# The causal mask of the score banks: added by VectorE while it takes the maximum, in one instruction per head

## The edit

The mask becomes 128 x 512, zero except for the triangle in its last 128 columns. The mask matmul goes; the scoring matmuls close the bank themselves. VectorE runs one `tensor_tensor_reduce` per head: it adds the last `width` columns of the mask to the head's scores, writes the sum as bf16 to one of two scratch rows, and leaves the maximum. 88 instructions on VectorE become 128, and the semaphore counts heads and not banks. The small buffers of the fp4 weight preparation move into the scratch space.

```diff
-        identb, mask_qk = (sb(name, [P, P], BF16) for name in ("identb", "mask_qk"))
+        identb, mask_qk = sb("identb", [P, P], BF16), sb("mask_qk", [P, SEQ], BF16)
+        a_masked = sb("a_masked", [P, 2, SEQ], BF16)
...
-                pool.wait_ge(a_max_done, MAXES * (gi + 1))
+                pool.wait_ge(a_max_done, NT * HG * (gi + 1))
...
-                dve.tensor_reduce(a_mx[:, g % 2, t, first:first + heads],
-                                  bank("a_max", n, sl)[:, 0:heads * width].rearrange("p (h w) -> p h w", w=width), AX.X,
-                                  ALU.max).then_inc(a_max_done, 1)
+                if gi == 0 and sl == 0:
+                    dve.wait_ge(masks_done, 3)
+                    dve.wait_ge(w4["chain"], W4_STEPS)
+                for k in range(heads):
+                    done = heads_through(n, sl) - heads + k
+                    if done >= 2:
+                        dve.wait_ge(a_max_done, done - 1)
+                    dve.tensor_tensor_reduce(a_masked[:, done % 2, 0:width], bank("a_max", n, sl)[:, k * width:(k + 1) * width],
+                                             mask_qk[:, SEQ - width:SEQ], 1.0, LOWEST, ALU.add, ALU.max,
+                                             a_mx[:, g % 2, t, first + k:first + k + 1]).then_inc(a_max_done, 1)
...
-                dst, width = take("a_max", n, sl, a_max_done, NG * MAXES * n + sl + 1), (t + 1) * P
+                dst, width = take("a_max", n, sl, a_max_done, heads_through(n, sl)), (t + 1) * P
                 for k in range(heads):
                     h = g * HG + first + k
-                    pe.matmul(dst[:, k * width:(k + 1) * width], qs[n][0:MROW, h, t * P:(t + 1) * P],
-                              ks[n][0:MROW, h, 0:width], start=(k == 0), stop=False)
-                last = pe.matmul(dst[:, 0:heads * width].rearrange("p (h w) -> p h w", w=width)[:, :, t * P:width],
-                                 identb[:, :], mask_qk[:, :].unsqueeze(1).broadcast_to([P, heads, P]),
-                                 start=False, stop=True)
+                    last = pe.matmul(dst[:, k * width:(k + 1) * width], qs[n][0:MROW, h, t * P:(t + 1) * P],
+                                     ks[n][0:MROW, h, 0:width], start=(k == 0), stop=(k == heads - 1))
                 last.then_inc(a_max_pe, 1)
```

More of the change, by code:

```diff
@@ L36 @@
 MASKED = -1e30
+LOWEST = -3e38
 MINUS_ONES = 0xBF80BF80
@@ L380, in attention_layers, with heads_through @@
         w4 = fp4_weight_buffers(ctx, nc, used, [a_pt[name][i][:, :, :].rearrange("p j t -> p (j t)")[:, 0:COLS]
-                                                for name, i in (("A", 0), ("A", 1), ("B", 0))])
+                                                for name, i in (("A", 0), ("A", 1), ("B", 0))],
+                                a_masked[:, :, :].rearrange("p i t -> p (i t)").bitcast(F32))
+        def heads_through(n, sl):
+            g = NG * n + sl // MAXES
+            return NT * HG * g + sum(heads for _, _, heads in MAX_SLOTS[:sl % MAXES + 1])
         def xcols(n, tile=0, tiles=1):
@@ L483, in later_constants @@
                 pool.wait_ge(masks_done, 1)
-                pool.affine_select(out=mask_qk[:, :], in_=mask_qk[:, :], compare_op=ALU.is_ge, fill=MASKED, base=0,
+                triangle = mask_qk[:, SEQ - P:SEQ]
+                pool.affine_select(out=triangle, in_=triangle, compare_op=ALU.is_ge, fill=MASKED, base=0,
                                    pattern=[[-1, P]], channel_multiplier=1).then_inc(masks_done, 1)
@@ L1016, in a_maxima @@
                     pe.wait_ge(stacked[n][STACK_OF[g]], STACK_DMAS * 16 * stack_use("a", n))
-                if n == 0 and sl == 0:
-                    pe.wait_ge(masks_done, 3)
-                dst, width = take("a_max", n, sl, a_max_done, NG * MAXES * n + sl + 1), (t + 1) * P
+                dst, width = take("a_max", n, sl, a_max_done, heads_through(n, sl)), (t + 1) * P
                 for k in range(heads):
                     h = g * HG + first + k
-                    pe.matmul(dst[:, k * width:(k + 1) * width], qs[n][0:MROW, h, t * P:(t + 1) * P],
-                              ks[n][0:MROW, h, 0:width], start=(k == 0), stop=False)
-                last = pe.matmul(dst[:, 0:heads * width].rearrange("p (h w) -> p h w", w=width)[:, :, t * P:width],
-                                 identb[:, :], mask_qk[:, :].unsqueeze(1).broadcast_to([P, heads, P]),
-                                 start=False, stop=True)
+                    last = pe.matmul(dst[:, k * width:(k + 1) * width], qs[n][0:MROW, h, t * P:(t + 1) * P],
+                                     ks[n][0:MROW, h, 0:width], start=(k == 0), stop=(k == heads - 1))
                 last.then_inc(a_max_pe, 1)
@@ L1197, in _, with fp4_weight_buffers @@
                     a_project_out(n)
-def fp4_weight_buffers(ctx, nc, used, space):
-    def sb(name, shape):
-        return ctx.enter_context(nc.sbuf_tensor(f"w4_{name}", shape, F32))
+def fp4_weight_buffers(ctx, nc, used, space, small):
+    count = COLS // QB
     w4 = dict(zip(("raw", "y", "magic"), space))
-    w4 |= {name: sb(name, [P, COLS // QB, 1]) for name in ("amax", "scale", "inv")}
+    w4 |= {name: small[:, i * count:(i + 1) * count].unsqueeze(2) for i, name in enumerate(("amax", "scale", "inv"))}
     for name in ("zeroed", "loaded", "chain", "turned", "copied"):
```

## The program it belongs to

```python
scores = einsum('bqhd,bkhd->bhqk', q, k) * d ** (-0.5)
scores = where(mask, -inf, scores)          # mask: key after query
attn = softmax(scores, axis=-1)
ctx = einsum('bhqk,bkhd->bqhd', attn, v)
```

## The kernel as it stood

| what | value |
|---|---|
| time, median of 3 runs | 502.55 us (501.8 to 503.43) |
| the profiled execution's own time | 500.97 us |
| its span, slowest core | 499.2 us (all cores 496.4 to 499.2) |
| TensorE matmul busy | 366.8 us, 73% |
| VectorE busy | 404.3 us, 81% |
| ScalarE busy | 317.0 us, 64% |
| GpSimd busy | 168.8 us, 34% |
| mean granted TensorE clock, the slowest core | 0.88 |

### Its profile

The page is one execution under the profiler, slowest core; times in us unless marked ns, Lnnn a source line. Parts: engine busy times, 40 slices in busy tenths (PEclk is TensorE's granted clock), DMA queues, the critical chain, the costliest instruction groups (busy, mean ns, idle before and its releaser), DMA issues. The chain is left out here.

```text
span 499.2 us, 6829 instructions; the slowest of 8 cores (496.4 to 499.2 us)
## 1 busy us (share of the span) xinstructions
PE 366.8 (73%) x2023; PEld 160.1 (32%) x2023; DVE 404.3 (81%) x928; ACT 317.0 (64%) x799; POOL 168.8 (34%) x242
## 2 busy tenths in 40 slices
PE   2758878598899988999888888755475337578475
PEld 1412213121353444443221222123255113255245
DVE  5998999979988569818999989676986799846983
ACT  4559999879568634699889989913243523434242
POOL 5243001120144321531120110033454689813653
PEclk9889999788999999999999989966797755599678
DMA  4454400023200350234024300000100000000001
GB/s 115 123 166 146 150 1 1 1 75 111 90 3 2 95 160 25 57 86 137 0 57 123 98 0 1 2 0 16 48 2 1 0 0 0 1 1 1 0 1 42
DMA packets 18158, 24.19 MB, mean 48 GB/s; under 512 B 3751, under 2 KB 15402, under 8 KB 17258
## 3 DMA queue, kind: packets, MB, share of 16 engines
q1 hardware_dynamic: 18122, 23.76, 16.6%
HBM read 16.74 MB, written 6.82 MB: 47 GB/s over the span
## 5 line engine op out<-in xcount | busy, mean ns | idle before, releaser
L603 ACT ACTIVATE exps<-ring,f_negmax 128x512 f32<-128x512 f32 x256 | 172.7, 773 | 21.4 <-DVE f_negmax L799 20.0
L799 DVE TENSOR_REDUCE f_negmax<-ring 128x1 f32<-128x512 f32 x256 | 156.8, 675 | 17.5 <-PE ring L995 17.4
L995 PE MATMUL ring<-qs,ks 125*128 125x512 bf16 x256 | 85.5, 402 | 31.7 <-ACT exps L603 26.1
L603 ACT ACTIVATION_READ_ACCUMULATOR exps<-ring,f_negmax 128x1 f32 x256 | 75.0, 293 | 0.0
L1006 PE MATMUL f_av<-exps,f_vs 128*32 128x512 f32 x512 | 70.1, 646 | 5.7 <-POOL f_vs L524 5.7
L995 PEld LDWEIGHTS ring<-qs,ks 125*128 125x128 bf16 x256 | 21.9, 98 | 111.3 <-ACT exps L603 94.0
L524 POOL TENSOR_TENSOR f_vs<-f_v,f_inv 128x64 f32<-128x64 f32 x32 | 9.4, 294 | 138.4 <-DVE f_inv L806 138.4
L885 DVE TENSOR_REDUCE a_mx<-ring 128x1 f32<-128x384 f32 (+3 forms) x88 | 50.0, 629 | 6.1 <-PE ring L1024 5.8
L1022 PE MATMUL ring<-ks,qs 125*128 125x128 bf16 (+3 forms) x128 | 28.3, 301 | 3.3 <-DMA qs<-scratch_q 1.6
L1651 ACT ACTIVATE s_hm<-s_hm,s_minus_magic 128x352 f32<-128x352 f32 x16 | 9.4, 587 | 29.0 <-DVE s_hm L1781 29.0
L1006 PEld LDWEIGHTS f_av<-exps,f_vs 128*32 128x32 f32 x512 | 12.6, 114 | 32.7 <-issue 20.0
(11 more groups left out here) (250 smaller groups left out, 730.3 us busy)
## 6 DMA issues: line engine op xcount, KB each, us to landing
ks<-scratch_k SPq DMA_DIRECT2D x36, 96.0 KB
qs<-scratch_q SPq DMA_DIRECT2D x36, 96.0 KB
ks<-scratch_k SPq DMA_DIRECT2D x18, 192.0 KB
qs<-scratch_q SPq DMA_DIRECT2D x18, 192.0 KB
scratch_q<-parts_q SPq DMA_DIRECT2D x6, 384.0 KB, 3.9
scratch_k<-parts_k SPq DMA_DIRECT2D x6, 384.0 KB, 4.3
scratch_q<-parts_q SPq DMA_DIRECT2D x6, 256.0 KB, 4.3
x<-in_L_attn_x SPq DMA_DIRECT2D x2, 256.0 KB, 3.9
```

What stands on the lines that cost most here:

```text
L603: act.activation(pt[q % NBUF][:, j, i * SEQ:(i + 1) * SEQ], bank("f_scores", n, r), ACT.Exp, bias=f_negmax[:, r % 16:r % 16 + 1], accum_ou ...
L799: dve.tensor_reduce(f_negmax[:, r % 16:r % 16 + 1], bank("f_scores", n, r), AX.X, ALU.max, negate=True).then_inc(f_max_done, 1)
L995: pe.matmul(dst, ks[b][0:MROW, h, kb * P:(kb + 1) * P], qs[b][0:MROW, h, :], start=True, stop=True).then_inc(f_sc_pe, 1)
```

## Measured

New time over old: 1.0051, so slower.

| what | before | after |
|---|---|---|
| time, median | 502.55 us (5 runs) | 504.9 us (5 runs) |
| ratio, 95% interval | | 1.0051 [1.0036, 1.0066] |
| span of the profiled execution, slowest core | 499.2 us | 503.6 us |
| TensorE matmul busy, instructions | 366.8 us, 2023 | 365.8 us, 1935 |
| VectorE busy, instructions | 404.3 us, 928 | 410.5 us, 1096 |

What follows compares the result with a forecast made beforehand. The prediction took VectorE as the tighter of two nearly full engines from 127.5 to 213.9 us. About +6 us on VectorE and -3 us from TensorE gave about +3 us: 505.5 us, range 498.5 to 512.

Steps and rivals of the forecast that it cites:

- VectorE is the tighter engine there: From 127.5 to 213.9 us both engines are nearly full; VectorE, busy 72.4 of 88 us, was taken as the tighter.
- The mask matmuls are worth 10 us of TensorE and 3 us of time: Removing 88 mask matmuls at the maxima frees an estimated 10 us of TensorE time; 3 us credited, little being on the path.
- The extra instructions cost 3.2 us, all in the banks with two or four heads, the wide ones nothing: On VectorE at the maxima, 256-wide instructions add 1.4 us, 128-wide 1.8 us; 384- and 512-wide cost the same as before.
- The pitch (start to start) read from four 128-wide instructions of the same form: VectorE instructions were to start about 0.08 us plus columns apart: 0.61, 0.48, 0.35, 0.21 us for 512, 384, 256, 128.
- Another 3 us in case the accumulator read and the added wait do not hide: On VectorE at the maxima, unhidden reads and waits would add 0.03 to 0.08 us each, 4 to 10 us; 3 taken.
- the two terms that were put in by judgement: At the maxima: 3 us added for VectorE's reads and waits possibly not hiding, 3 us credited for TensorE's removed mask matmuls.
- VectorE's 6.2 us: VectorE's added time at the maxima: 3.2 us for extra instructions + 3 us for reads and waits that may not hide.
- TensorE's 3 us: Time credited at the maxima for the 88 removed mask matmuls, out of an estimated 10 us of TensorE time.
- The alternative that TensorE's order paces the maxima: At the maxima, most of TensorE's 10 us returns against VectorE's 3.2; ends about 497 us; no own chance, faster overall 0.29.

## Afterwards

### Why the prediction was right

The kernel became 2.6 us slower (ratio 1.0051, interval 1.0036 to 1.0066; medians 502.55 and 504.9 us), and the forecast was 3 us slower, 505.5 us. The main cause of the measured outcome is VectorE's added time in the maxima: 128 instructions, one per head, do what 88 reductions did, on the engine that paces this part. By their start-to-start distances they take 52.64 us where the reductions took 48.48 us; of these 4.2 us, 2.6 come from the 40 further instructions and 1.6 from the fused form, which is slightly slower than a plain reduction. The part of the kernel from the first maximum to GpSimd's last cast of the maxima, called the stretch here, grew from 86.4 to 89.85 us (medians of the eight cores), and from there to the end it is 285.2 us in both.

- *VectorE is the tighter engine there.* Right. With the 88 mask matmuls put back beside the new form, the kernel took 1.0047 times the time before, as good as without them (1.0051). Of TensorE's freed time a good part became waiting of its weight loads for maxima: 11.2 us where it was 4.7.
- *The mask matmuls are worth 10 us of TensorE and 3 us of time.* The 3 us was too much. With the mask matmuls left out of the kernel before and nothing put in their place it became 1.6 us faster (ratio 0.9969, 0.9945 to 0.9994), and only 0.4 us on the middle one of the eight cores; beside the new VectorE form they are worth 0.35 us of the stretch. The 10 us of TensorE's own time was not measured.
- *The extra instructions cost 3.2 us, all in the banks with two or four heads, the wide ones nothing.* The place was right, the size nearly. With the new form in those banks alone the stretch was 3.2 us longer; in the one-head banks alone it was 0.7 us longer, most of it as one wait of VectorE for TensorE that grew from 1.3 to 1.9 us and isn't there in the changed kernel. By the start-to-start distances the wide ones cost 0.64 us and not nothing. The pitch (start to start) read from four 128-wide instructions of the same form, 0.21 us, came true to a hundredth (0.2125), and so did 0.35, 0.48 and 0.61 for the wider ones. The reductions' own pitch, 0.60 us for 512 columns and not 0.61, and 0.465 us for 384, made the rest: 4.2 us by pitches instead of 3.2.
- *Another 3 us in case the accumulator read and the added wait do not hide.* Too much. The read lies wholly inside the next instruction's record and no gap stands before a waiting instruction. Against plain reductions, one per head, the new form starts 0.010 to 0.015 us later each, 1.6 us over 128. Those plain reductions alone, with the mask matmuls kept, already cost 0.34% (0.20 to 0.49) and 1.8 us of the stretch; the form adds 2.0 us, 0.4 of them in four normalisations of VectorE that took 1.8 us instead of 1.41, which the prediction did not have.

So the two terms that were put in by judgement, 3 us against the change and 3 us for it, were both too large, and their errors cancelled: VectorE's 6.2 us measured 3.8 of the stretch, TensorE's 3 us measured 0.35. That the sum came so near was luck; that VectorE's part outweighed TensorE's was not. The alternative that TensorE's order paces the maxima, with an end at 497 us, is refuted by the kernel without mask matmuls, which should then have gained 5 us and gained 1.6 (at most 2.8 by the interval).

The Trainium skill, "VectorE: DVE Perf Modes", section "The TRN2 errata — SBUF-src ops pay a fixed extra latency per instruction", says of instructions with a source in SBUF that a large tile pays an instruction's fixed latency once and many small ones pay it each, and advises 512 elements or more. The runs, with a source in PSUM, agree in direction: one reduction over 512 columns starts the next 0.60 us later, four over 128 take 4 x 0.198 = 0.79 us.

The same section of the Trainium skill's "VectorE: DVE Perf Modes" has an fp32 `tensor_tensor` at (N + 151) / 0.96 ns; an estimate from that formula is 291 ns for 128 columns and 691 for 512. The records of the fused form, 0.28 to 0.29 and 0.69 us, agree with it; as the price of one more instruction in a row it would be too high here, since they start 0.2125 and 0.61 us apart.

### What to carry to other kernels

Before work is moved from one engine to another, ask which of the two waits for the other in that stage, and price the move by start-to-start distances of the same kind of instruction, not by record lengths or busy time: 21.5 us of TensorE's busy time bought between 0.35 us (beside the new form) and 1.6 us (without it). When an operation that worked on several heads at once has to be split into one per head, count the instructions that this adds on the busier engine; here splitting alone, without any new arithmetic, cost 0.34%. A stage's own length, taken on all cores between two fixed events, differed by 0.1 to 0.9 us between the cores of most kernels here (1.7 us in one), where the interval of whole runs was 1.5 us wide at best; but look into each core where they fall in two groups, as without the mask matmuls (85.6 or about 87 us).

### What the runs showed of the hardware

- The accumulator read behind VectorE's fused add-and-maximum (0.08 us) costs next to nothing: it runs under the next instruction, and the whole form is 0.010 to 0.015 us slower in a row than a plain reduction of the same width (0.2125 against 0.198 us at 128 columns, 0.61 against 0.60 at 512), with a mask operand and a bf16 output besides.
- Plain reductions of fp32 from PSUM, one head each, start 0.198, 0.333, 0.465 and 0.60 us apart for 128, 256, 384 and 512 columns. An estimate from the first and the last: 0.134 us per 128 columns and 0.064 us that don't depend on the width.
- Back-to-back VectorE instructions overlap by 0.07 to 0.08 us even where each of them waits on a semaphore that a recent one counts up (a 512-wide record of 0.69 us, starts 0.61 us apart).
- Four 128-column normalisations on VectorE, while the third of the eight groups of maxima is taken, took 1.8 us instead of 1.41 in the two kernels with the fused form in all banks (the changed one, and the same with the mask matmuls put back), on every core. A pair of GpSimd's selects started 1.08 to 1.10 us after the first of them there (1.65 us before the change). With the fused form only in the banks of two or four heads, the pair started 1.13 us after it; the normalisations then took 1.41 us and the pair 1.35 us instead of 1.22. So either engine can be the one that takes longer; what decides it was not tried.
